# Graph attention layer on one core: a node product of 288 instead of 511 columns, a bound in place of a norm, splits moved into the first block, and a tail by row groups

### What does this kernel compute?

```python
h = relu(layernorm(x))                       # per row, 256 wide
y, theta = h[:, 1:], clip(h[:, :1], 1 + eps)
logx = arccosh(theta) * y / norm(y)          # 255 wide
Wx = logx @ W_gcn                            # "z", 255x255 weights
n = norm(Wx)                                 # hyperbolic exp and log map: h_in has direction z, length acosh(cosh(n))
h_in = concat([0, logmap0(proj(expmap0(Wx)))])
h = h_in @ W_att
e = h @ a_att[:256] + (h @ a_att[256:]).T
att = softmax(where(adj > 0, e, -9e15), axis=1)
h_prime = att @ h
out = x + expmap0(sigmoid(logmap0(proj(elu(h_prime)))))
```

### Which lines change?

The node product uses 32 of the 255 z columns and the 256 feature columns (288 in one product, both tiles of a pair behind one semaphore). The sum of absolute values of the 32 columns (a lower bound for the norm) and the largest column norm of the joined weights replace the exact norm; the general branch loads x again and computes the exact norms. The weights need no norm any more, and are computed in one part at the end of the loop. No tile is split within the node phase: ScalarE interleaves high parts with the first block's scalings, VectorE takes some of them. The weight preparation is reordered, transposes without use are put into gaps on TensorE (`keep_warm`), and in the last unit of the last block the product goes row group by row group, each normalised on its own.

```diff
+            def z_copy(n):
+                dve.wait_ge(z_multiplied, n + 1)
+                dve.tensor_scalar(xz_t[:, 2 * n:2 * n + 2, :], zp[n % 2][:, :, F0:Z1], 1.0, None, ALU.mult)\
+                   .then_inc(z_copied, 1)
+                dve.tensor_reduce(zb[:, 2 * n:2 * n + 2], zp[n % 2][:, :, Z0:F0], AX.X, ALU.add,
+                                  apply_absolute_value=True).then_inc(z_bounded, 1)
...
-                        i = pe.matmul(zp[k % 2][e][:, 0:2 * D - 1], hT[k % 2][:, h, e, :], wg[:, h, :],
+                        i = pe.matmul(zp[n % 2][:, e, Z0:Z1], hT[n % 2][:, h, e, :], wg[:, h, Z0:Z1],
                                       start=(h == 0), stop=(h == DH - 1))
...
+            def node_pair(n):
+                hT_copy(n)
+                if n + 2 < PAIRS:
+                    h_tiles(n + 2)
+                if n + 1 < PAIRS:
+                    h_square(n + 1)
...
+        def high_by_act(t):
+            return t < UT or (t >= 2 * UT and t % UM != UM - 1)
...
+                    if first and u == 0 and j > 0:
+                        high_part(j)
+                    if first and 0 < u < UNITS - 1:
+                        high_part((u + 1) * UT + j)
+                    if not (first and u < 2):
                         act.wait_ge(multiplied, (n - 2) * UT + (j + 1))
...
+            keep_warm(acc[0][1], 60)
             turn_weights()
+            keep_warm(acc[0][1], 4)
             join_weights()
...
+            keep_warm(pm, 10)
             pe.wait_ge(extremes_ready, 1)
...
+            joined_copy()
             dve.wait_ge(x_loaded[1], 16 * QUAD)
             statistics(1, range(CT))
             mean_parts()
+            h_square(0)
             mean_square()
+            square_weights()
             variance()
             variance_eps()
...
+            for n in range(PAIRS):
+                c, k = n // CP, n % CP
+                new, ready = 1 < c + 2 < CHUNKS, 1 < c + 1 < CHUNKS
+                z_copy(n)
...
+                if n + 2 < PAIRS:
+                    h_square(n + 2)
...
+                if n in (PAIRS - 10, PAIRS - 6):
+                    turn_unit(0, (n - (PAIRS - 10)) // 4)
...
+            def multiply_by_rows(ib, b, u):
+                for k in range(RT):
+                    for j in range(UT):
+                        t = u * UT + j
+                        pe.wait_ge(scaled, ib * TILES + (t + 1))
+                        i = pe.matmul(acc[b][k][:, :], ms[:, t % SLOTS, k * P:(k + 1) * P],
+                                      g[:, t, :, :].rearrange("p s d -> p (s d)"),
+                                      start=(t == 0), stop=(t == TILES - 1))
+                    i.then_inc(row_summed, 1)
...
-                normalise(j, 1, range(RT))
-                elu(j, 1)
+                for k in range(RT):
+                    normalise_row(j, 1, k)
+                    if k > 0:
+                        elu_row(j, 1, k - 1)
+                elu_row(j, 1, RT - 1)
```

### What does the profiler show before the change?

How to read it: one execution, slowest core, us unless ns; L and a number is a source line. 1 busy time by engine, 2 the same in 40 slices (tenths; PEclk the granted TensorE clock), 3 DMA queues, 4 the chain that set the end, 5 groups by cost and what they waited for, 6 DMA issues and landing times.

```text
span 1088.5 us, 17605 instructions
## 1 busy us (share of the span) xinstructions
PE 1028.2 (94%) x4755; PEld 473.3 (43%) x4755; DVE 829.7 (76%) x1981; ACT 916.9 (84%) x1660; POOL 204.8 (19%) x263
## 2 busy tenths in 40 slices
PE   4999888999999999999999999999999999999990
PEld 2444434544444444444444444444444444444440
DVE  5665769868887878787878787878787878787836
ACT  2667787979998989898989898989898989898953
POOL 0100004213222222121313131212222222220000
PEclk9999998999999999999999999999999999999995
DMA  9920008999999999999999999999999999997000
GB/s 216 223 49 1 0 1 134 216 210 191 196 176 169 174 168 173 171 170 176 165 182 159 188 155 189 157 187 160 186 161 172 168 177 165 168 171 135 0 20 21
DMA packets 157457, 160.49 MB, mean 147 GB/s; under 512 B 5230, under 2 KB 153324, under 8 KB 157420
## 3 DMA queue, kind: packets, MB, share of 16 engines
q0 software_dynamic: 135168, 134.23, 76.5%
q1 hardware_dynamic: 22252, 25.82, 8.4%
HBM read 285.86 MB, written 8.39 MB: 270 GB/s over the span
## 4 chain that ended last, share of the span: by engine, by line
PE 90%; DVE 5%; ACT 3%; issue 1%; DMA 0%; SPq 0%; ACTq 0%; DVEq 0%
PE acc L601 82%; PE acc L549 6%; DVE st L669 1%; PE acc L539 1%; ACT gbuf L350 1%; PE acc L580 1%; ACT junk_a L357 1%; DMA xz<-in_x 0%; DVE junk_v L723 0%; PE acc L529 0%; DVE xz L716 0%; ACT gbuf L383 0%; ACT L343 0%; DVE mT L827 0%; DVE raw L822 0%
## 5 line engine op out<-in xcount | busy, mean ns | idle before, releaser
L601 PE MATMUL acc<-gbuf,ms 128*128 128x512 f16 x4096 | 888.5, 380 | 2.5 <-ACT ms L451 2.5
L451 ACT ACTIVATE ms<-mT,s 128x512 bf16<-128x512 bf16 x1024 | 678.9, 713 | 61.6 <-DVE mT L827 6.2
L601 PEld LDWEIGHTS acc<-gbuf,ms 128*128 128x128 bf16 x4096 | 400.8, 98 | 485.7 <-issue 5.9
L315 POOL DMA_DIRECT2D xz<-in_adj x128 | 107.5, 846 | 413.7 <-DVE mT L827 269.5
L827 DVE STREAM_TRANSPOSE mT<-xz 128x2048 uint32<-128x2048 uint32 x64 | 147.7, 2309 | 48.3 <-ACT ms L451 44.5
L827 DVE STREAM_TRANSPOSE mT<-raw 128x2048 uint32<-128x2048 uint32 x64 | 147.8, 2310 | 33.8 <-ACT ms L451 29.5
L315 POOL DMA_DIRECT2D raw<-in_adj x128 | 96.5, 760 | 366.0 <-DVE mT L827 337.3
L549 PE MATMUL acc<-wg,gbuf 128*128 128x511 f32 x256 | 116.4, 597 | 0.4 <-ACT gbuf L363 0.4
L822 DVE TENSOR_SCALAR raw<-raw 128x8192 bf16<-128x8192 bf16 x32 | 72.7, 2273 | 2.3 <-issue 2.2
L822 DVE TENSOR_SCALAR xz<-xz 128x8192 bf16<-128x8192 bf16 x32 | 73.3, 2291 | 0.5
L549 PEld LDWEIGHTS acc<-wg,gbuf 128*128 128x128 f32 x256 | 46.6, 192 | 47.9 <-issue 46.7
(11 more groups left out here) (131 smaller groups left out, 526.3 us busy)
## 6 DMA issues: line engine op xcount, KB each, us to landing
raw<-in_adj POOLq DMA_DIRECT2D x128, 512.0 KB, 9.6
xz<-in_adj POOLq DMA_DIRECT2D x128, 512.0 KB, 8.8
xz<-in_x SPq DMA_DIRECT2D x32, 256.0 KB, 13.2
xz<-in_x SPq DMA_DIRECT2D x16, 512.0 KB, 3.3
out_rows<-xz SPq DMA_DIRECT2D x16, 512.0 KB, 3.0
gbuf<-in_L_gnn_W_att SPq DMA_DIRECT2D x1, 128.0 KB, 4.3
gbuf<-in_L_gnn_a_att SPq DMA_DIRECT2D x1, 128.0 KB, 4.3
wg<-in_L_gnn_W_gcn SPq DMA_DIRECT2D x1, 127.5 KB, 4.3
```

What stands on the lines that cost most here:

```text
L315: pool.dma_start(dst, adj_v[ib, a, :, :, q * QN:(q + 1) * QN]).then_inc(adj_loaded[q], 16)
L451: act.activation(ms[:, (u % 2) * UT + j, :], src, ACT.Copy, scale=beta[:, u * UT + j:u * UT + j + 1]).then_inc(scaled, 1)
L601: i = pe.matmul(acc[b][k][:, :], ms[:, t % SLOTS, k * P:(k + 1) * P], g[:, t, :, :].rearrange("p s d -> p (s d)"), start=(t == 0), stop=(t ...
```

### How fast was the old version?

| what | value |
|---|---|
| median of three executions | 1090.51 us |
| profiled execution, its own time / span | 1090.17 / 1088.5 us |
| TensorE / VectorE / ScalarE busy | 1028.2 / 829.7 / 916.9 us |
| last node product starts, lasts | 154.72, 3.70 us |
| first aggregate product starts | 168.09 us |
| TensorE busy from 290 to 1050 us | 760.00 of 760.00 us |
| ScalarE's last scaling run starts, lasts | 1043.10, 5.89 us |
| last aggregate products start, last | 1059.89, 2.17 us |

### Did it help?

New time over old: 0.9457, so faster.

The changed kernel takes 1031.51 us (1031.01 to 1031.73), the kernel before 1090.45 us in the same comparison: a ratio of 0.9457, 95% interval 0.9441 to 0.9474. In the two profiled executions the span falls from 1088.5 to 1030.1 us, by 58.4.

A forecast was written before the change was run, and what follows sets the result against it. VectorE was taken to bound the changed node loop at about 2.6 us a pair. From 1090.5: - 53 (earlier first product) + 6 (first block) + 3 (lockstep) - 3.5 (tail) = 1043 us, range 1031 to 1057.

The forecast's parts named there:

- The pair: Node loop, TensorE: products scaled by columns from 3.44 to 1.94 us, with transposes 2.4 us a pair instead of 3.88.
- Who bounds it: Node loop: the bound moves from TensorE to VectorE, about 2.6 us a pair on average, 83 us for the loop.
- Splits in the first block: First aggregate block: splits moved there load ScalarE with 70 us against 64 of products and column sums; 6 us charged.
- Lockstep: Node loop: engines running one after the other, charged 3 us.
- The chain behind the loop: From loop end to first aggregate product: shortened slightly, from about 9 to 8 us.
- The tail: Behind the last product: normalising starts 5 us before that product ends, so the last ELU comes about 3.5 us earlier.
- The strongest rival: Node loop: copies, squares, transposes in lockstep keep 3.9 us a pair; first block costs 6 us; 1093 us; slower 0.03.

### Why was the prediction right, and where its terms were off?

The forecast was 1043 us, with a range of 1031 to 1057; the kernel took 1031.51. The direction and the main step were right: a shorter product makes the loop over node pairs shorter. The engine that was said to bound the new loop was the wrong one, and the time came out 11.5 us below the forecast, near the edge of the range.

**Main cause.** The kernel is faster because the loop over 32 node pairs shrank from 137.5 us (20.92 to 158.42) to 83.9 (21.60 to 105.51). The product of 288 instead of 511 columns takes 1.94 instead of 3.44 us. With 511 columns put back alone the changed kernel took 1073.41 us, 41.9 more. But the columns pay that much only because other parts of the change let TensorE run without gaps: with 288 columns put alone into the kernel before it took 1072.63 us, a gain of only 19.8. With two squares a pair put back on ScalarE, as the exact norm needed them, the changed kernel took 1049.28, 17.8 more. These gains overlap and cannot be added.

**The pair: right in size.** The forecast scaled 3.44 us by the columns to 1.94 and added 0.44 for transposes. That is what the chain shows, 2.38 a pair.

**Who bounds it: wrong.** The forecast then moved the bound to VectorE, at 2.6 us a pair. But from 27.1 to 72.4 us TensorE was busy for 45.30 of 45.30 us. One more copy of 128x256 on VectorE in every pair cost 1.9 us in all, where a full engine would have cost about 6 (each copy moves the next start by 0.20 us). The step that failed is to multiply the mean duration of an instruction by its count. So added up, VectorE's instructions in the new loop do come to 83.3 us, the 2.6 a pair of the forecast; but the engine was busy for only 66.7 of 83.9 us. On these engines most instructions start before the one ahead has ended. In the kernel before, eight statistics of 0.41 us stand in a run of 2.72 us, so 0.34 each (chain of that kernel: start us, us, what):

```profile
7.43 2.72 DVE st L669 x8
```

In the changed kernel the copy of two tiles lasts 0.69 us with its successor 0.60 us behind. VectorE was full only around the early comparison and transposes: from 74.4 to 87.1 us it was busy for 12.5 of 12.7 us and held TensorE up. That the loop's length was still met, 83.9 us against 83 forecast, is luck: it comes from another sum, 32 x 2.38 = 76.2 us, and 7.7 of gaps and of products at the lower clock behind them. (A loop of 83 us that starts at 23 ends at 106, not at 107 as the forecast has it.)

**Splits in the first block: 6 us charged, 1.65 measured, and for other reasons.** The forecast put 64 scalings of 0.71 and 50 high parts of 0.50 on ScalarE, 70 us against 64. The count was wrong, since ScalarE has 44, and the durations overlap here too: 0.61 and 0.40 us from start to start, so 64 x 0.61 + 44 x 0.40 = 57 us. By this ScalarE's load costs nothing. What the block lost and loses is something else. Before, its first 32 products took 2.98 us longer than the next 32 (6.93 us), with a mean granted clock of 0.71 from 168.1 to 178.1 us (the same chain):

```profile
168.09 9.91 PE acc L601 x32
```

Without that loss the block of 64.3 us would be one of 61.3, and against this the new block of 65.95 has 4.6 us of waits. About 1.5 lie in and just behind its first 32 products, where ScalarE delivers a tile every 1.01 us while four products take 0.87. About 3.1 lie in the next two units, where TensorE waits 1.49 and 0.70 us for VectorE's splits. The clock counts for nothing there now: without the transposes that keep it up the block took 65.97 us. With 56 instead of 44 high parts on ScalarE the kernel took 1032.83 us and the block 68.0, since in single units ScalarE was then slower than the products, though not in the sum.

**Lockstep: 3 us charged, none seen** while statistics ran: the pairs stand at 2.38 us one behind the other. In the kernel before with only its columns cut, it was real: pairs took 3.6 us though no engine was full. The changed loop normalises two pairs ahead into four buffers instead of one pair ahead into two. That this look-ahead broke the ring is argued from the waits; it was not tried alone.

**The chain behind the loop: 8 us forecast, 5.86 measured** (105.51 to 111.37; 9.67 before). Computing the roots and radii before the last products took more of it away than assumed.

**The tail: 3.5 us forecast, 3.3 in the traces, 3.4 with the old tail put back.** The last ELU starts 5.4 us behind the last product instead of 7.0, and the first three rows' squares no longer stand behind it, so that the root starts after 6.4 instead of 9.8 us.

Together: the first product came 3.7 us earlier than forecast, 3 us of lockstep and 4.35 of the first block were not paid, and the tail gave 0.2 less: 10.9 of the 11.5 us. The strongest rival, pairs that stay at 3.9 us in lockstep, did not happen. (Its 1093 us would have been the time of before within 0.3%, not a slower end.)

**What was left.** Two stalls in the new loop could be removed: moving one square root on ScalarE behind a copy gave 1026.86 us, spreading VectorE's early comparison and transposes 1026.72, and both 1021.67, 0.9357 of the time before (0.9345 to 0.9369). One of six executions of the kernel with the root moved alone took 5853 us, which is not explained; the kernel with both contains that edit.

### What carries over to other kernels?

When an engine's load is added up from a profile, take the distance between starts in a run of instructions, not the mean duration of one times the count: here that was 0.34 against 0.41 us and 0.61 against 0.71, and it decided which engine was thought to be full. Do so stage by stage: with 56 high parts ScalarE's load fitted into the block as a whole, and yet it set the pace of units that held eight of them. A faster product in a loop over three engines pays only if the others have room and look-ahead; test the single part in the old kernel too, where 288 columns gave 20 us and not 42. After such a change look for the few long instructions of another engine (4.6 us in one go against pairs of 2.4) and for an instruction that waits in front of one that need not.

### What was not expected of the hardware?

A gap on TensorE can cost more than itself: behind idle times of 2.9 and 3.3 us, 8 products took 3.85 and 4.21 us instead of 1.95, and the granted clock over these products was 0.56 and 0.51 in the mean. They ran mostly at the lower of the two levels, 1.2 instead of 2.4 GHz. The Trainium skill, "TensorE: Matmul & The Clock Gate", section "What's actually happening", says that the clock is halved behind idleness; the doubled time agrees. The gap right ahead does not explain all of it: with the root moved behind the copy, the first node product stood only 0.16 us behind the transposes ahead of it, and its 8 still took 3.90 us. Yet keeping the clock up was worth nothing where TensorE was not the bound: without the 97 transposes that have no use the kernel took 1031.53 us, against 1031.51 with them.
